# A decoder layer on one core: nibbles of the gate and up weights as fp16 bit patterns, pair banks freed singly, attention stack in 4 KB rows

## The diff under test

- The stack: the weights of q and k are reordered on ScalarE so that a channel's 8 heads lie on neighbouring partitions, and a gather moves rows of 8 heads x 256 x 2 bytes = 4 KB instead of 512 bytes. The keys and the first 8 query heads are gathered as soon as their halves are written; the first set waits for these alone. The second copy of the keys' halves is no longer made. The swapped halves of the weights are a view of a copy with 64 columns more.
- The nibbles of gate and up: VectorE makes whole rows of 1376 words, `(w & mask) | 0x6400`, once for each of the four nibble places (an extra pass per matrix makes the 16-bit words). TensorE reads the low half of each word as fp16 through a scaled identity; a constant in the zero points' matmul takes off the rest. The cast on ScalarE and the shift on VectorE per unit are gone for these 24 units and stay for the 11 of down. For one nibble place in four there is a second lane matmul.
- The rows of up are made in the lead ahead of the slots, those of gate in the first three slots.
- A unit's zero-point bank is free when ScalarE has copied it, its scale bank when VectorE has used it; the scales' matmul comes behind the nibbles'.
- The copy of the maxima's high half is a maximum of two operands on VectorE instead of a copy.
- The plan: 12 maxima ahead of the slots instead of 16, gate and up units over 17 slots instead of 16, down units from slot 23 instead of 20. The table of the rotation comes in 8 transfers issued by ScalarE's queue at the start.

```diff
 MAGIC = 12582912.0
+EXP10 = 0x6400
+NIB_CONST = (1024.0, 64.0, -15360.0, 1024.0)
...
 SLOTS = B * SETS * PAIRS
-MAX_LEAD = 8
-SPLIT_END_AT = 4
-CTX_REST_AT = 12
-GU_SLOTS = 16
+MAX_LEAD = 6
+SPLIT_END_AT = 6
+CTX_REST_AT = 4
+UNPACK_UP = (11, 13)
+UNPACK_GATE = (0, 3)
+GU_SLOTS = 17
...
 POST_END = 8
-DOWN_FIRST = 4
+DOWN_FIRST = 7
...
 FFN_EARLY = 8
-FILL = (1, 1, 0, 2, 1, 1, 1, 1, 1, 2)
+FILL = (2, 1, 1, 3, 0, 1, 0, 1, 1, 2)
...
     extra = {z: [] for z in range(SLOTS + 1)}
+    for z, step in spread([("unpack", (0, c)) for c in range(DC)], *UNPACK_GATE):
+        extra[z].append(step)
...
     lead = max_steps(0, 2 * MAX_LEAD)
+    unpack_up = spread([("unpack", (1, c)) for c in range(DC)], *UNPACK_UP)
+    assert max(at for at, _ in unpack_up) < len(lead)
...
             plan += ctx
+        plan += [step for at, step in unpack_up if at == n]
...
                          for n in range(2))
-        tern = sb("tern", [P, DC * (WALL + WV)], BF16)
-        w_q = tern[:, 0:DC * WALL].rearrange("p (c n) -> p c n", c=DC)
-        w_swap = tern[:, DC * WALL:DC * (WALL + WV)].rearrange("p (c n) -> p c n", c=DC)
+        tern = sb("tern", [P, DC * (QKC * QKW + P)], BF16)
+        w_qk = tern[:, 0:DC * QKC * QKW].rearrange("p (k n) -> p k n", n=QKW)
+        w_v = tern[:, DC * QKC * QKW:DC * (QKC * QKW + P)].rearrange("p (c n) -> p c n", c=DC)
...
         w_abs = probs_flat[:, DC * D:2 * DC * D].rearrange("p (c n) -> p c n", c=DC)
+        def nib_lanes(m, c, piece):
+            n0, nn = PIECES[piece]
+            return w_gu[:, m, c, n0:n0 + nn].bitcast(FP16).rearrange("p (n a) -> p n a", a=2)[:, :, 0]
...
                 return (self.n - 1) % 2
-            def take(self, eng=None):
+            def fill_lanes(self, pe):
+                if self.n >= 2 and pair_items[self.n - 2] is None:
+                    pe.wait_ge(pair_free[self.n % 2], self.n // 2)
+                elif self.n >= 2:
+                    pe.wait_ge(centred_ready, units.index(pair_items[self.n - 2]) + 1)
                 self.n += 1
-                if eng is not None:
-                    eng.wait_ge(pair_full, self.n)
+                return (self.n - 1) % 2
+            def fill_scales(self, pe):
+                if self.n >= 3:
+                    pe.wait_ge(pair_free[(self.n - 1) % 2], (self.n - 1) // 2)
+            def take(self, eng):
+                self.n, self.scores = self.n + 1, self.scores + 1
+                eng.wait_ge(pair_full, self.scores)
+                return (self.n - 1) % 2
+            def take_lanes(self, eng, n):
+                self.n += 1
+                eng.wait_ge(lanes_full, n + 1)
...
                     sp.wait_ge(halves_ready, halves)
-                    n = 2 if c == QKC - 1 else 1
-                    sp.dma_start(scratch[b, c:c + n].rearrange("c p a t -> p c (a t)"),
-                                 qk_halves[b][:, c:c + n, :, :].rearrange("p c a t -> p c (a t)")).then_inc(scratch_ready, 16)
-                    if halves % QKC == 0:
-                        sp.wait_ge(scratch_ready, 16 * halves)
-                        for r, a, kc in ((0, 0, QKC - 1), (1, 0, QKC), (2, 1, QKC), (3, 1, QKC - 1)):
-                            dst = qk_stack[DH * r:DH * (r + 1), b, :, :]
-                            src = scratch[b, :, :, a, :].rearrange("c (j d) t -> d (c j) t", d=DH)
-                            sp.dma_start(dst[:, 0:HEADS, :], src[:, 0:HEADS, :]).then_inc(stack_ready[b], 16)
-                            sp.dma_start(dst[:, HEADS:, :], src[:, kc * KV:(kc + 1) * KV, :]).then_inc(stack_ready[b], 16)
+                    part = 0 if c == QKC - 1 else 1 if c == 0 else 2
+                    sp.dma_start(scratch[b, c].rearrange("a p t -> p a t"), qk_halves[b][:, c, :, :]).then_inc(scratch_ready[b][part], 16)
+                    rows = [(r, qk_stack[DH * r:DH * (r + 1), b, :, :]) for r in range(4)]
+                    if c == 0:
+                        sp.wait_ge(scratch_ready[b][0], 16)
+                        for r, dst in rows:
+                            sp.dma_start(dst[:, HEADS:, :].rearrange("d j t -> d (j t)"),
+                                         scratch[b, QKC - 1, r % 2].rearrange("(d j) t -> d (j t)", d=DH)).then_inc(stack_ready[b][0], 16)
+                        sp.wait_ge(scratch_ready[b][1], 16)
+                        for r, dst in rows:
+                            sp.dma_start(dst[:, 0:SET, :].rearrange("d j t -> d (j t)"),
+                                         scratch[b, 0, r // 2].rearrange("(d j) t -> d (j t)", d=DH)).then_inc(stack_ready[b][0], 16)
+                    if c == QKC - 2:
+                        sp.wait_ge(scratch_ready[b][2], 16 * (QKC - 2))
+                        for r, dst in rows:
+                            sp.dma_start(dst[:, SET:HEADS, :].rearrange("d (c j) t -> d c (j t)", j=SET),
+                                         scratch[b, 1:QKC - 1, r // 2].rearrange("c (d j) t -> d c (j t)", d=DH)).then_inc(stack_ready[b][1], 16)
...
                     k = ring.fill(pe, bank_free)
-                    for a, w in enumerate((w_q, w_swap)):
+                    for a in range(2):
                         for kc in range(DC):
-                            last = pe.matmul(dve_bank[k][:, a * S:(a + 1) * S], w[:, kc, c * P:(c + 1) * P],
+                            last = pe.matmul(dve_bank[k][:, a * S:(a + 1) * S], w_qk[:, kc * QKC + c, a * HALF:a * HALF + P],
...
                     for kc in range(DC):
-                        last = pe.matmul(act_bank[:, 0:P], rowT[:, kc, i * P:(i + 1) * P], w_q[:, kc, WV:WALL],
+                        last = pe.matmul(act_bank[:, 0:P], rowT[:, kc, i * P:(i + 1) * P], w_v[:, kc, :],
...
                         pe.wait_ge(rows_cleared, 1)
-                    if i == (SETS * b, 0, 0):
-                        pe.wait_ge(stack_ready[b], 16 * 8)
+                    if q == 0 and pair == 0 and s % SETS < 2:
+                        pe.wait_ge(stack_ready[b][s % SETS], 16 * (8 if s % SETS == 0 else 4))
...
                                          for m in (z_rows, s_rows))
-                    a = pairs.fill(pe)
+                    a = pairs.fill_lanes(pe)
                     pe.matmul(st_bank[0:kk, 2 * a, 0:nn], onehot[:, col, 0:kk], zeros, start=True, stop=False)
-                    pe.matmul(st_bank[0:kk, 2 * a + 1, 0:nn], onehot[:, col, 0:kk], scales, start=True, stop=True)
-                    pe.wait_ge(nib_ready, n + 1)
-                    pe.matmul(st_bank[0:kk, 2 * a, 0:nn], ident16[0:kk, 0:kk], nib16[0:kk, n % 2, 0:nn],
-                              start=False, stop=True).then_inc(pair_full, 1)
+                    if kind == "gu":
+                        pe.wait_ge(rows_unpacked, DC * (1 - m) + (c + 1 if c != 2 else DC))
+                        lanes = [(identq[:, 0, :] if c == 1 else identh[:, :], nib_lanes(m, c, piece))]
+                        if c == 2:
+                            lanes.append((identq[:, 1, :], nib_lanes(m, 3, piece)))
+                        for e, (weights, nib) in enumerate(lanes):
+                            last = pe.matmul(st_bank[:, 2 * a, 0:nn], weights, nib, start=False, stop=(e == len(lanes) - 1))
+                        last.then_inc(lanes_full, 1)
+                    else:
+                        pe.wait_ge(nib_ready, i + 1)
+                        pe.matmul(st_bank[0:kk, 2 * a, 0:nn], ident16[0:kk, 0:kk], nib16[0:kk, n % 2, 0:nn],
+                                  start=False, stop=True).then_inc(lanes_full, 1)
+                    pairs.fill_scales(pe)
+                    pe.matmul(st_bank[0:kk, 2 * a + 1, 0:nn], onehot[:, col, 0:kk], scales, start=True, stop=True).then_inc(scales_full, 1)
...
                 kk, nn = unit_size(units[n])
-                act.wait_ge(unpacked, n + 1)
-                if n >= 2:
-                    wait_taken(act, st_items[units[n - 2]])
+                act.wait_ge(unpacked, units[n][1] + 1)
+                wait_taken(act, st_items[units[n - 2]])
...
                 act.activation(unit_halves(units[n])[0], w_f32[0:kk, n % 2, 0:nn], ACT.Copy).then_inc(high_w, 1)
+            for j in range(SET):
+                act.dma_start(trig[j::SET, :, :].rearrange("d a t -> d (a t)"), cst[0:DH, P:P + 2 * S]).then_inc(in_trig, 16)
...
                     act.wait_ge(wscale_ready, 1)
-                    for n, (a, e) in enumerate(((WQ, WK), (WK, WV), (WV, WALL))):
-                        last = act.activation(w_raw[:, :, a:e], w_raw[:, :, a:e], ACT.Copy, scale=wscale[:, n:n + 1])
-                    last.then_inc(w_scaled, 1)
+                    turned = w_turn.rearrange("p (k c d j) -> p k c j d", k=DC, c=QKC, j=SET)
+                    raw = w_raw[:, :, 0:WV].rearrange("p k (c j d) -> p k c j d", c=QKC, j=SET)
+                    for kc in range(DC):
+                        act.activation(turned[:, kc, 0:QKC - 1, :, :], raw[:, kc, 0:QKC - 1, :, :], ACT.Copy, scale=wscale[:, 0:1])
```

(106 more changed lines are left out.)

## The computation

```python
q, k, v = [bitlinear(layernorm(x), W) for W in (Wq, Wk, Wv)]     # int8 rows, weights in -1, 0, 1
x = layernorm(x + bitlinear(softmax(rope(q) @ rope(k).T / 4) @ v, Wo))
x = layernorm(x + fake_quant(x) @ fake_quant(ctx))               # ctx 512 x 512 for each sequence
w4 = (qweight[:, None, :] >> shifts[None, :, None] & 15)         # 8 nibbles in one int32
W = (w4 - (zeros[g_idx] + 1)) * scales[g_idx]                    # gate and up 512 x 1376, down 1376 x 512
x = layernorm(x + (silu(x @ Wg) * (x @ Wu)) @ Wd)
```

## Baseline

| | before |
|---|---|
| median of 3 runs | 328.43 us (327.45 to 328.92) |
| profiled execution: own time, span | 329.48 us, 327.7 us |
| busy: PE, DVE, ACT, POOL | 218.4, 206.6, 172.1, 107.0 us |
| granted TensorE clock, mean | 0.892 of full speed |
| DMA | 10,933 packets, 15.16 MB, of which 8,512 packets under 2 KB |
| chain that ended last | PE 45%, DVE 29%, DMA 8%, issue 7%, ACT 6% |

### Its profile

The page is one execution under the profiler, slowest core; times in us unless marked ns, Lnnn a source line. Parts: engine busy times, 40 slices in busy tenths (PEclk is TensorE's granted clock), DMA queues, the critical chain, the costliest instruction groups (busy, mean ns, idle before and its releaser), DMA issues.

```text
span 327.7 us, 4185 instructions
## 1 busy us (share of the span) xinstructions
PE 218.4 (67%) x1366; PEld 122.8 (37%) x1366; DVE 206.6 (63%) x476; ACT 172.1 (53%) x286; POOL 107.0 (33%) x114
## 2 busy tenths in 40 slices
PE   0013564046766675676693846999888859999992
PEld 0013453011222222222232224666566314888740
DVE  1899779479498888888867764544336572533233
ACT  1589645842389794976527353877643502233200
POOL 1159899180044442433011121244421220222200
PEclk9999999555599999999876676999979989999998
DMA  7950658999100000000000000000000000000001
GB/s 211 404 223 0 227 197 86 97 145 88 9 3 2 0 1 3 0 3 1 3 0 1 0 0 4 0 3 0 2 0 2 0 1 32 34 2 0 2 25 40
DMA packets 10933, 15.16 MB, mean 46 GB/s; under 512 B 1440, under 2 KB 8512, under 8 KB 10400
## 3 DMA queue, kind: packets, MB, share of 16 engines
q1 hardware_dynamic: 10912, 14.89, 21.0%
HBM read 12.20 MB, written 2.62 MB: 45 GB/s over the span
## 4 chain that ended last, share of the span: by engine, by line
PE 45%; DVE 29%; DMA 8%; issue 7%; ACT 6%; POOL 2%; SPq 2%; DVEq 0%; ACTq 0%; POOLq 0%
PE dve_bank L716 18%; PE dve_bank L739 4%; DMA qk_stack<-qk_scratch 4%; DVE mrow L1208 4%; DVE region_a L1229 4%; PE pv_bank L739 3%; PE pv_bank L652 3%; DVE mhalf L1215 3%; PE dve_bank L594 3%; DVE stats L1028 2%; DMA qk_stack<-maxT 2%; PE st_bank L624 2%; DMA ident<-cst 2%; DVE nibbles L1053 2%; PE dve_bank L548 2%
## 5 line engine op out<-in xcount | busy, mean ns | idle before, releaser
L716 PE MATMUL dve_bank<-tern,w_gu 128*128 128x256 f16 (+1 forms) x528 | 62.0, 279 | 0.4 <-DVEq L1311 0.4
L1208 DVE TENSOR_REDUCE mrow<-dve_bank 128x2 f32<-128x512 f32 x64 | 43.0, 688 | 22.5 <-PE dve_bank L594 20.5
L716 PEld LDWEIGHTS dve_bank<-tern,w_gu 128*128 128x128 f16 (+1 forms) x528 | 53.3, 103 | 10.3 <-DVEq L1311 1.4
L950 POOL TENSOR_TENSOR w_gu<-region_a,w_gu 128x512 f16<-128x512 f32 (+1 forms) x24 | 26.6, 1108 | 59.6 <-ACT w_gu L784 59.6
L594 PE MATMUL dve_bank<-qk_stack 128*128 128x256 f16 x128 | 29.0, 327 | 23.1 <-DMA qk_stack<-qk_scratch 8.8
L877 ACT ACTIVATE probs<-st_bank 128x1024 f32<-128x1024 f32 x32 | 32.6, 1019 | 20.6 <-PE st_bank L638 20.6
L962 POOL TENSOR_TENSOR rstd<-mv,small 128x1 f32<-128x1 f32 x16 | 9.3, 579 | 80.8 <-DVE mv L1031 80.3
L1229 DVE TENSOR_TENSOR region_a<-nib,st_bank 128x512 f32<-128x512 bf16 (+2 forms) x35 | 22.5, 643 | 12.3 <-ACT nib L857 11.1
L1307 DVE SCALAR_TENSOR_TENSOR trig<-trig,dve_bank 128x256 f32<-128x256 f32 (+1 forms) x22 | 9.3, 421 | 31.6 <-ACT trig L922 31.4
L522 PE MATMUL act_bank<-ident,tmp 128*128 128x128 bf16 x48 | 5.9, 261 | 34.8 <-DVE tmp L1122 24.8
L857 ACT ACTIVATE nib<-st_bank 128x512 bf16<-128x512 f32 (+2 forms) x35 | 19.8, 565 | 13.2 <-PE st_bank L627 12.9
(11 more groups left out here) (172 smaller groups left out, 425.6 us busy)
## 6 DMA issues: line engine op xcount, KB each, us to landing
w_gu<-ctx SPq DMA_DIRECT2D x2, 1024.0 KB, 11.2
qk_stack<-qk_scratch SPq DMA_DIRECT2D x8, 256.0 KB, 9.0
region_a<-wT SPq DMA_DIRECT2D x1, 1536.0 KB, 8.7
state<-x SPq DMA_DIRECT2D x2, 512.0 KB, 6.4
region_a<-woT SPq DMA_DIRECT2D x1, 1024.0 KB, 11.6
out<-state SPq DMA_DIRECT2D x4, 256.0 KB, 2.0
packed_down<-qd SPq DMA_DIRECT2D x1, 768.0 KB, 7.6
w_gu<-qg SPq DMA_DIRECT2D x1, 688.0 KB, 5.0
```

Source lines behind the costliest of these rows:

```text
L716: last = pe.matmul(dve_bank[k][0:w, m * S:(m + 1) * S], lhs, rhs[:, c, tokens], start=(c == 0 and n == 0), stop=(c == DC - 1 and n == 2))
L950: pool.tensor_tensor(low, w_f32[0:kk, n % 2, 0:nn], high, ALU.subtract).then_inc(low_w, 1)
L1208: dve.tensor_reduce(mrow[:, q, 0, 2 * pair:2 * pair + 2], dve_bank[k][:, :].rearrange("p (e k) -> p e k", e=2), AX.X, ALU.max).then_inc(ba ...
```

## On the chip

Faster: a run takes 3.5% less time than it did.

The changed kernel takes 316.75 us (median of 4 runs, 316.49 to 318.55), the kernel before 328.68 beside it: ratio 0.9649, 95% interval 0.9599 to 0.9700, so 12 us are gone. The profiled execution took 316.93 us with a span of 315.1. PE is busy for 216.0 us, DVE 204.4, ACT 163.3, POOL 104.9, the mean granted clock is 0.911 of full speed, and DMA moved 7,717 packets with 14.90 MB. Some executions of the kernel before took over 1.5% longer than its fastest (two of seven beside the first four experiments, one of seven beside the last two), and the medians given here leave them out.

What follows compares the result with a forecast made beforehand. Bound by transfers before the slots, VectorE and its hand-overs in them, TensorE behind: 328.4 - 13 - 6 + 3 + 1 = 313.4, predicted as 313.5 us, with 304 to 323 holding it 8 times in 10.

Steps and rivals of the forecast that it cites:

- The first maximum at 61.5 us, once the gather is out of the way: Ahead of the slots: with longer rows and early-sent heads, the first maximum's matmul starts 5.5 us earlier than 66.8.
- The first scores at 72 us, 13 earlier: End of the lead: eight maxima, the issue and a 3 us landing bring first scores from 85.3 to about 72.
- Zero points that hold the passes until 69.8 us: In the lead: VectorE must wait for GpSimd's zero points, ending at 69.8 us, before making the rows of up.
- The fear that the passes stall the maxima by 4 us: Part of the strongest contrary case, 333 us in all: held by zero points, row passes stall the maxima 4 us.
- 13 us for ten row passes: VectorE: ten passes of 1376 words at about 1.3 us each cost 13 us, half in the lead's wait.
- The maxima's copy from 6.4 to 1.5 us: VectorE in the slots: the copy of the maxima, 6.4 us for nine, shrinks to near 1.5.
- 6 us for the slots: Slots: net gain of 6 us from removed shifts, smaller maxima copy and ScalarE's cast gone, against row passes.
- 3 us for the crowded late slots: Late slots, TensorE 37.7 us busy in 40: two more down units and four maxima cost 3 us.
- 1 us at the start: Start of the kernel: the earlier table transfers delay the first loads by about 1 us.

Runs made afterwards that it cites:

- the first four experiments: Stack's part alone on the kernel before, 322.40 us; changed kernel with old plan, 321.80; stack's part, new plan, old units, 322.49; changed kernel with 512-byte gathers, 320.35.
- the last two: Changed kernel with pair banks freed together, 320.65 us; changed kernel with the passes of up moved behind the first scores, 316.36 us.

## Looking back

### Why the prediction was right in direction and near in size, and which steps missed

The forecast was 313.5 us in a range of 304 to 323, by a sum of 13 us won up to the first scores, 6 in the slots, 3 lost in the crowded late slots and 1 lost at the start. Measured: 316.75 us, inside the range, 11.9 us faster where 15 were forecast.

The main cause of the 12 us is twofold, and the runs put a number on each part. With the stack's part alone (gathers in 4 KB rows, the keys and the first heads sent early) put into the kernel before, the time was 322.4 us, against 328.6 for the kernel before beside it: about 6, or 3 to 9 by the 95% interval. The remaining 5.7 us come from the units' new path and the new plan, and only from both together (new plan with old units 322.5, new units with old plan 321.8, both 316.75). Most of these 5.7 hang on freeing a unit's two banks one by one: with them freed together again the changed kernel took 320.65 us, about 4 of the 5.7 gone. Whether the freeing would win as much with the old units was not run.

- **The first maximum at 61.5 us, once the gather is out of the way.** Right: 62.14, 5.3 us earlier (67.46 before). It now starts 0.14 us behind VectorE's previous work. What was not in the forecast: with the pieces cut to 512 bytes again it still came at 62.32 us, so sending the first heads early is enough for this, and long rows are not needed for it.
- **The first scores at 72 us, 13 earlier. This step failed:** they came at 79.50, 5.8 earlier. Three things stood there. The maxima's rows were issued at 71.78, where the forecast leaves about 69 (72 less 3 for the landing); among the eight maxima ahead of them VectorE's small subtraction took 2.73 us for 0.17 elsewhere, beside an operation of GpSimd. The 3 us to land were too few: with the row passes moved behind the scores, these still waited until 77.10 for rows issued at 71.62, 5.5 us. And the passes stood on the path: I counted half of them into a wait of VectorE, and that wait was the one that I had just taken away. Between the first maximum and the first scores VectorE was now busy for 16.91 of 17.50 us, and its passes stood in the list ahead of the maxima that TensorE needs out of the way. By an estimate from these times (a landing of 5.5 us in the changed kernel, too) the three are worth 2.8, 2.5 and 2.2 of the 7.5 us. Not even the last part was there to be had by moving the passes: that kernel took 316.36 us, since 1.9 of the 2.4 us won at the scores were lost in the slots.
- **Zero points that hold the passes until 69.8 us.** GpSimd ended them at 70.46, and VectorE reached the passes at 71.55, so this wait did not occur. Another one did: the first pass took 3.02 us for the 0.93 of the same pass over gate, while GpSimd's subtraction ran from 71.06 to 73.84. With the passes moved behind the scores it started at 75.06, after that subtraction, and took 0.94. The fear that the passes stall the maxima by 4 us came true in part: with the passes moved the scores came 2.4 us earlier.
- **13 us for ten row passes.** They took 11.4: 0.87 us for an undisturbed one and not 1.3. I had scaled the time of a 512-word shift (0.50 us in the mean, 0.48 undisturbed) with the length; 2.7 times the words took 1.8 times as long.
- **The maxima's copy from 6.4 to 1.5 us.** Failed: the operation that stands in its place took 5.5 us for ten, 0.56 each for 0.71. It met the same waits: of the ones in the slots, one took 0.92 us and ended with an operation of GpSimd that ran from 87.57 to 88.73.
- **6 us for the slots.** Too small: 8.6 (74.2 to 65.6). VectorE's work fell by 5.1 us, where the forecast's own terms leave about 9.4 (11.0 and 4.9 off, half of 13 back), mostly because the maxima's copy did not shrink and more maxima now stand in these slots; the rest of the 8.6 is waiting. The freeing of banks one by one was not in my sum at all, and it is worth 3.1 us of this stretch.
- **3 us for the crowded late slots.** Right in its net effect, wrong in its parts: the feed-forward slots took 8.7 us longer, but the stretch ahead of them, which lost down units, 6.7 less; together 2.0 lost, 1.0 less than priced. With the old units the plan alone changed nothing (322.49 for 322.40).
- **1 us at the start.** Right: VectorE's first statistics began at 9.09 us for 8.33, the first product of q and k at 36.80 for 35.62. It comes with the stack's part: with that alone the product began at 36.77.

So the misses cancelled in part, which is luck: 6.2 us too much ahead of the scores (13 less 1 at the start were forecast, 5.8 came), against 2.6 too little in the slots and 1.0 too much for the late slots. Of the gain in the slots 3.1 us come from a step that the forecast left out. Why the new units win nothing with the old plan is shown only as far as where it is lost (between quantising and feed-forward, 42.8 us for 40.6); the cause there was not tried.

### What to carry to other kernels

Work that is moved "into a wait" needs a check of whether the same change takes that wait away; then it can stand on the path: here the first scores came 2.4 us later for it. In a list that every engine walks in order, the resource to free early is the one that the next item in the list waits for: two banks that one item fills can be given back at two times (here about 4 us of 317). And a plan's constants and the code it places belong together: tried one at a time, each may look worthless (here 322.5 and 321.8 us for 322.4, and 316.75 with both).

### What the runs showed of the hardware

A small VectorE operation between two SBUF tiles can cost as much as a GpSimd operation beside it. The kernel after, with the rows in order of time:

```profile
64.98 2.79 POOL L1056 TENSOR_TENSOR region_a<-region_a 96x1376 f32<-96x1376 f32 x1 [7.67 <-ACT region_a L904]
65.06 2.73 DVE L1279 TENSOR_TENSOR mhalf<-mrow,mhalf 128x8 f16<-128x8 f32 x1
...
67.82 2.68 DVE L1271 TENSOR_REDUCE mrow<-dve_bank 128x2 f32<-128x512 f32 x4
67.86 2.60 POOL L1066 TENSOR_SCALAR z_rows<-w_gu 32x1024 bf16<-32x1024 int32 x3
```

The subtraction of 8 columns, 0.17 us elsewhere, took 2.73 and ended with GpSimd's operation; the four reductions from PSUM right behind took their usual 0.67 us each, with GpSimd busy the whole time. In the kernel before, the copy that stands ahead of the subtraction had met such a wait, 2.64 us for 0.17. Replacing it by a maximum of two operands mostly moved the wait: over the whole execution copy and subtraction took 10.1 and 4.4 us before, maximum and subtraction 6.5 and 6.8 after. The Trainium skill, in "SBUF — State Buffer", section "SBUF: two separate sides", has the two engines share one port pair that is held for a whole instruction, also against a VectorE operation with two SBUF inputs when GpSimd reads SBUF; the 2.73 us agree.

The issuing queue pays for pieces: four gathers of 64 KB took 1.81 us to issue with rows of 4 KB and 2.52 with rows of 512 bytes, 0.45 and 0.63 us each.
